# Leaving out semaphore waits that other waits of the same engine already imply, in a fused decoder layer

**Trace summary.** How to read it: one execution, slowest core, us unless ns; L and a number is a source line. 1 busy time by engine, 2 the same in 40 slices (tenths; PEclk the granted TensorE clock), 3 DMA queues, 4 the chain that set the end, 5 groups by cost and what they waited for, 6 DMA issues and landing times.

```text
span 236.6 us, 7747 instructions
## 1 busy us (share of the span) xinstructions
PE 212.4 (90%) x2168; PEld 175.7 (74%) x2169; DVE 184.7 (78%) x663; ACT 172.4 (73%) x663; POOL 161.1 (68%) x398
## 2 busy tenths in 40 slices
PE   7799586999899999999999999999999999998650
PEld 3588475879798878897899869699779987785220
DVE  3485267446888998769998979999889788899984
ACT  4899686696587788899868889879664886645350
POOL 5566456367565878887678788778558776758662
PEclk9999999799999999999999999999999999999996
DMA  4896565164505310253005140235452010000000
GB/s 113 240 285 166 145 148 138 39 158 126 133 5 147 100 53 2 47 145 106 0 15 136 29 124 3 68 114 141 112 147 72 5 48 4 14 0 10 13 22 22
DMA packets 33720, 20.09 MB, mean 85 GB/s; under 512 B 20496, under 2 KB 31248, under 8 KB 33680
## 3 DMA queue, kind: packets, MB, share of 16 engines
q1 hardware_dynamic: 32992, 19.35, 31.7%
q10 hardware_dynamic: 688, 0.26, 0.4%
HBM read 14.16 MB, written 5.24 MB: 82 GB/s over the span
## 4 chain that ended last, share of the span: by engine, by line
PE 52%; DMA 12%; SPq 10%; DVE 9%; issue 7%; POOL 6%; ACT 1%; DVEq 0%; POOLq 0%; ACTq 0%
PE ps L973 11%; PE ps L1056 6%; DMA qk_scratch<-qk_parts 5%; PE ps L926 5%; PE ps L848 5%; PE ps L937 5%; PE ps L995 4%; PE ps L904 4%; SPq L345 3%; DMA k_stack<-qk_scratch 3%; SPq L346 3%; DMA q_stack<-nmT 3%; PE ps L906 2%; DVE acc L2531 2%; PE ps L1036 1%
## 5 line engine op out<-in xcount | busy, mean ns | idle before, releaser
L2401 DVE TENSOR_REDUCE neg_max<-ps 128x4 f32<-128x512 f32 x64 | 43.2, 680 | 12.6 <-PE ps L906 12.0
L1719 ACT ACTIVATE probs<-ps 128x512 f32<-128x512 f32 x64 | 38.3, 603 | 6.8 <-PE ps L926 6.6
L973 PE MATMUL ps<-xT,guT 128*128 128x128 f32 x256 | 34.1, 277 | 0.1
L1056 PE MATMUL ps<-w_moe,y2T 128*128 128x512 f32 x64 | 33.0, 603 | 0.0
L973 PEld LDWEIGHTS ps<-xT,guT 128*128 128x128 f32 x256 | 31.2, 192 | 1.1 <-issue 0.8
L468 POOL TENSOR_TENSOR rs<-ms,neghalf 128x1 f32<-128x1 f32 x48 | 27.6, 576 | 4.0
L529 POOL TENSOR_SCALAR_AFFINE_SELECT probs<-probs 128x600 f32<-128x600 f32 x32 | 24.2, 756 | 9.0 <-ACT probs L1719 7.9
L468 POOL TENSOR_TENSOR lrs<-ve,neghalf 128x1 f32<-128x1 f32 x48 | 26.5, 552 | 4.0
L904 PE MATMUL ps<-k_stack,q_stack 125*128 125x128 bf16 x256 | 25.3, 222 | 4.1 <-DMA k_stack<-qk_scratch 4.1
L926 PE MATMUL ps<-q_stack,k_stack 128*128 128x128 bf16 x256 | 25.5, 223 | 3.4 <-DMA q_stack<-nmT 3.4
L904 PEld LDWEIGHTS ps<-k_stack,q_stack 125*128 125x128 bf16 x256 | 19.2, 100 | 9.0 <-issue 5.8
(11 more groups left out here) (154 smaller groups left out, 603.5 us busy)
## 6 DMA issues: line engine op xcount, KB each, us to landing
q_stack<-qk_scratch SPq DMA_DIRECT2D x48, 96.0 KB
k_stack<-qk_scratch SPq DMA_DIRECT2D x48, 96.0 KB
qk_scratch<-qk_parts SPq DMA_DIRECT2D x16, 192.0 KB, 2.4
ctx_sb<-in_ctx_dram SPq DMA_DIRECT2D x4, 256.0 KB, 4.2
qk_scratch<-qk_parts SPq DMA_DIRECT2D x16, 64.0 KB, 2.6
out_dram<-x_all SPq DMA_DIRECT2D x16, 64.0 KB, 1.6
x_all<-in_x_dram SPq DMA_DIRECT2D x2, 256.0 KB, 3.0
raw<-in_L_ffn_Wi_dram SPq DMA_DIRECT2D x1, 512.0 KB, 5.5
```

What stands on the lines that cost most here:

```text
L973: last = nc.tensor.matmul(view(fill, k)[:, n, :], guT[:, g, n * P:(n + 1) * P], xT[:, 1, b, :], start=True, stop=True)
L1056: nc.tensor.matmul(as_one(view(fill, k)), y2T[:, b, :], w_moe[:, 4 * n:4 * n + 4, :], start=True, stop=True).then_inc(S[("moe_m0_ps", "moe ...
L1719: nc.scalar.activation(probs[:, b, n, :, :], view("probs", 4 * k + n), ACT.Exp, scale=HD ** -0.5).then_inc(S["att_p"], 1)
L2401: nc.vector.tensor_reduce(neg_max[:, b, QUARTER * n:QUARTER * n + QUARTER], view("scores", 4 * k + n), AX_X, ALU.max, negate=True).then_in ...
```

**Old kernel.**

| what | value |
|---|---|
| three runs | 239.68, 241.13, 244.62 us |
| profiled execution | 238.44 us |
| its span, first to last instruction | 236.6 us |
| outside the span | 1.8 us |
| instructions | 7747 |
| busy share PE / DVE / ACT / POOL | 90 / 78 / 73 / 68% |
| mean granted TensorE clock | 0.984 |

**Reference program.**

```
x  = layernorm(x + block(x))
       block: x += min_gru(rmsnorm(x))            # linear recurrence over the 128 tokens
              x += sliding_attention(rmsnorm(x))  # 16 heads of width 8, causal
              x += glu_ffn(rmsnorm(x))            # width 512
x  = layernorm(x + cross_attention(x, ctx, ctx, mask))   # one head of width 128
x  = layernorm(x + moe(x))                        # 8 experts, the best 2 of a softmax
```

**Change tried.** In some sixty places a wait is left out, and nothing else is changed: no call, no order, no bank. What is left out is implied for every tile by other waits of the same engine. An example: `ffn_moments(k)` waited for `ffn_y1` of tile k - 2, which DVE itself writes, before it overwrote the mean and variance that this step reads. In `moe_experts` PE waited for `moe_xT` of tile k, though `moe_logits(k)`, which stands ahead of it in PE's list, has the same wait. `ffn_xT` is waited for by `ffn_gate` now, and no longer again by `ffn_up`.

The diff, cut to its core (the other places have the same form):

```diff
             def power(src, dst, ready, k, rsd, scale, eps, tmp, used):
 
-                after_all(pool, (ready, k + 1), (used, k - 1))
+                after(pool, ready, k + 1)
                 nc.gpsimd.tensor_scalar(tmp, src, scale, eps, ALU.mult, ALU.add).then_inc(S[rsd], 1)
...
             def att_values(k):
                 b = k % 2
-                after(pe, "max_v", k + 1)
                 after(pe, "att_kept", 2 * (k + 1))
                 bank_free(pe, "att_values", k)
...
                 if k == 0:
                     pe.wait_ge(S[("w_m0", "w_m1")[n]], 1)
-                after(pe, "moe_xT", k + 1)
                 bank_free(pe, fill, k)
...
             def xat_exp(k):
                 b = k % 2
                 after(act, "xat_sm", k + 1)
-                after(act, "xat_pT_ps", k - 1)
-                after(act, "xat_rd", k - 1)
...
             def gru_scan(k):
                 b = k % 2
                 after(dve, "gru_xs", k + 1)
                 after(dve, "gru_decay", k + 1)
-                after(dve, "gru_hT_ps", k - 1)
...
             def ffn_moments(k):
                 b = k % 2
-                after_all(dve, ("ffn_stats", k + 1), ("ffn_y1", k - 1))
+                after_all(dve, ("ffn_stats", k + 1))
                 nc.vector.bn_aggr(mv[:, 0, b, :], stats[:, 0, b, :]).then_inc(S["ffn_mv"], 1)
 
             def ffn_layernorm(k):
                 b = k % 2
-                after(dve, "xat_xT_ps", k - 1)
-                after(dve, "xat_y1b", k - 1)
                 layernorm_apply(0, k, b, z[:, 0, b, :], y1[:, b, :], "ffn_rs1", "ffn_y1")
...
                 after(dve, "xat_rd", k + 1)
                 after(dve, "xat_y_ps", k + 1)
                 after(dve, "xat_y1b", k + 1)
-                after(dve, "xat_y2", k - 1)
...
             def xat_layernorm(k):
                 b = k % 2
-                after(dve, "moe_xT_ps", k - 1)
                 after(dve, "moe_high", k - 1)
                 layernorm_apply(1, k, b, z[:, 1, b, :], y2[:, b, :], "xat_rs", "xat_y2")
...
             def moe_choose(k):
                 b = k % 2
-                after(dve, "moe_top", k + 1)
-                after(dve, "moe_c", k - 1)
                 nc.vector.memset(top[:, b, CHOSEN:EXPERTS], NO_LOGIT).then_inc(S["moe_pick"], 1)
...
             def moe_sum(k):
                 b = k % 2
                 after(dve, "moe_out", k - 1)
-                after_all(dve, ("moe_high", k + 1), ("moe_acc", 3 * k + 3))
+                after_all(dve, ("moe_high", k + 1))
```

More of the change, by code:

```diff
@@ L888, in v_project @@
                     pe.wait_ge(S["w_qkv"], 1)
-                after(pe, "qkv_xT", k + 1)
                 bank_free(pe, "v_project", k)
@@ L969, in ffn_hidden @@
                 b = k % 2
-                after(pe, "ffn_xT", k + 1)
                 bank_free(pe, fill, k)
@@ L979, in ffn_gate @@
                     pe.wait_ge(S["w_gate"], 1)
+                after(pe, "ffn_xT", k + 1)
                 ffn_hidden(k, "ffn_gate", 0, "ffn_gate_ps")
@@ L1022, in xat_scores @@
                 after(pe, "xat_xT", k + 1)
-                after(pe, "ctx_kv", k + 1)
                 bank_free(pe, "xat_scores", k)
@@ L1632, in squares, with normalize @@
                 nc.scalar.activation(junk[:, n, b, :], src, ACT.Square, accum_out=ss[:, n, b:b + 1]).then_inc(S[done], 1)
-            def normalize(k, src, n, rsd, done, used):
+            def normalize(k, src, n, rsd, done):
                 b = k % 2
-                after_all(act, (rsd, 2 * (k + 1)), (used, k - 1))
+                after(act, rsd, 2 * (k + 1))
                 nc.scalar.activation(xn[:, n, b, :], src, ACT.Copy, scale=rs[:, n, b:b + 1]).then_inc(S[done], 1)
@@ L1648, in gru_normalize @@
                 b = k % 2
-                normalize(k, x_all[:, k, :], 0, "gru_rs", "gru_xn", "gru_xT_ps")
+                normalize(k, x_all[:, k, :], 0, "gru_rs", "gru_xn")
             def gru_copy(k):
@@ L1662, in gru_tanh @@
                 after(act, "gru_gates_ps", k + 1)
-                after(act, "gru_xs", k - 1)
-                after(act, "gru_decay", k - 1)
                 gates = view("gru_gates", k)
@@ L1735, in ffn_squares @@
                 after(act, "att_x2", k + 1)
-                after(act, "ffn_rs", 2 * (k - 1))
                 squares(x1_all[:, k, :], 2, b, "ffn_ss")
@@ L1811, in moe_scale @@
                 after(act, "moe_c", k + 1)
-                after(act, "moe_pairs", k - 1)
                 for e in range(4):
@@ L2439, in ffn_out @@
                 after(dve, "ffn_x02", k + 1)
-                after(dve, "ffn_y1", k - 1)
                 nc.vector.tensor_tensor(z[:, 0, b, :], view("ffn_down", k)[:, 0, :], x02[:, b, :], ALU.add).then_inc(S["ffn_z"], 1)
@@ L2445, in ffn_stats @@
                 after(dve, "ffn_z", k + 1)
-                after(dve, "ffn_mv", k - 1)
                 nc.vector.bn_stats(stats[:, 0, b, :], z[:, 0, b, :]).then_inc(S["ffn_stats"], 1)
@@ L2470, in xat_reciprocal @@
                 after(dve, "xat_p", k + 1)
-                after(dve, "xat_z", k - 1)
                 nc.vector.reciprocal(xat_l[:, b, 1:2], xat_l[:, b, 0:1]).then_inc(S["xat_rd"], 1)
@@ L2485, in xat_stats @@
                 after(dve, "xat_z", k + 1)
-                after(dve, "xat_mv", k - 1)
                 nc.vector.bn_stats(stats[:, 1, b, :], z[:, 1, b, :]).then_inc(S["xat_stats"], 1)
@@ L2490, in xat_moments @@
                 b = k % 2
-                after_all(dve, ("xat_stats", k + 1), ("xat_y2", k - 1))
+                after_all(dve, ("xat_stats", k + 1))
                 nc.vector.bn_aggr(mv[:, 1, b, :], stats[:, 1, b, :]).then_inc(S["xat_mv"], 1)
@@ L2521, in moe_weights @@
                 after(dve, "moe_e", k + 1)
-                after(dve, "moe_z", k - 1)
                 nc.vector.reciprocal(moe_l[:, b, 1:2], moe_l[:, b, 0:1]).then_inc(S["moe_rd"], 1)
@@ L2534, in moe_mix @@
                 after(dve, "moe_m1_ps", k + 1)
-                after(dve, "moe_c", k + 1)
-                after(dve, "moe_z", k - 1)
                 term(4, 0, y2[:, b, :], "moe_acc")
@@ L2553, in moe_stats @@
                 after(dve, "moe_z", k + 1)
-                after(dve, "moe_mv", k - 1)
                 nc.vector.bn_stats(stats[:, 2, b, :], z[:, 2, b, :]).then_inc(S["moe_stats"], 1)
```

42 lines of the change are left out of this document (8 added, 34 removed).

**Outcome.** Change in run time: -1.0%.

The changed kernel took 238.82 us (median of 22 runs, 236.12 to 241.85), the kernel before 241.88 us (median of 22, 239.68 to 244.88) on the same chip. The ratio is 0.9896, with a 95% interval of 0.9867 to 0.9925: about 2.5 us faster, within the 2% band. The forecast was a gain of 0.8 us. Ratios here leave out disturbed executions, which the medians of all executions do not, so the two can differ: in the second measurement more than half of the executions of before are left out, and the plain medians (239.18 against 241.59 us) give 0.990.

A forecast was written before the change was run, and what follows sets the result against it. PE was taken to bound 60 to 205 us, DVE and handoffs the last 32 us, DMAs partly the start. Gains of 0.2 + 0.3 + 0.3 = 0.8 us took the 241.1 us median to 240.3 us, range 237.0 to 243.0 us.

The forecast's parts named there:

- named signs of being wrong: 60 to 205 us shorter by over 2 us, last stage by 2 or more, or a second 0.50 clock stretch before 205.
- picture of the middle stage: From 60 to 205 us PE is full, 142.7 of 145 us; faster other engines can give at most 2.3 us.
- Step 1, behind work: Wait instructions hide behind the preceding step; in DVE's last stage some show, 0.2 us taken of at most 2.5 us.
- short predecessors that the step named: A MEMSET or an accumulator reading is too short to cover a wait instruction, which can then cost about 0.05 us.
- Step 2, the real wait in a wait instruction: DVE's y norms after `lrs`: handoff of 0.12 us shortens to 0.03, or 0.06 to 0.12 with `xat_rs`; 0.3 us gained.
- Step 3, PE: 61 PE wait instructions go, mostly hidden by the sequencer running ahead; 0.3 us taken, a tenth of 3.1 us.
- Nothing on the path: Rival: no removed wait is on the path, so the time stays 241.1 us; chance 0.22.
- Wait instructions are paid in line: Rival: wait instructions cost in full where an engine was just released, 5.6 us gained, 235.5 us; chance 0.10.
- A second drop of the clock: Rival: PE stands longer for DMAs at the start and loses its clock again, 1.8 us slower, 242.1 us; chance 0.08.

The follow-up runs named there:

- the second measurement: The changed kernel run once more on another chip, against the kernel before: 239.18 against 241.59 us, ratio 0.9983 [0.9933, 1.0033].
- PE alone: The change's edits for PE only, all other engines as in the kernel before: 240.77 us, ratio 1.0008 [0.9962, 1.0054].
- DVE alone: The change's edits for DVE only, all other engines as in the kernel before: 238.03 against 240.42 us, ratio 0.9955 [0.9913, 0.9997].
- POOL held back in before: The kernel before with two waits added on POOL, keeping two POOL steps apart from two DVE steps: 239.85 against 241.59 us, ratio 0.999 [0.9943, 1.0037].
- after + waits on DVE: The changed kernel with three long-true waits added behind the first wait of nearly every DVE step: 245.04 against 239.93 us, ratio 1.0273 [1.0163, 1.0382].

**Why the prediction was right or wrong.**

**The total.** 238.8 us lay in the range of 237.0 to 243.0 and within 2%, as forecast with 0.89. The gain was somewhat under-sized: 0.8 us against 1.1 to 1.4 us in the traces (1.3 to 1.9 by the estimate without DMAs), 2.5 us in the first measurement and 0.4 us in the second. That the sum came this near is partly luck, since its three terms (0.2, 0.3 and 0.3 us) erred in opposite ways, as told below. None of the named signs of being wrong came: the last stage lost 0.5 to 0.6 us, not 2, and no second stretch with a clock of 0.50 turned up ahead of 205 us. Its picture of the middle stage lacked one thing, the score stacks: PE waited over 1 us for one in after.

**Step 1, behind work: right as mechanism, mis-sized.** Taken 0.2 us of at most 2.5, all in the last stage. The last 69 instructions of DVE lost 0.5 to 0.6 us in every kernel whose only change on DVE is that its waits are out. Half of this went at the short predecessors that the step named: reading the accumulator started 0.11 us behind the end of the step ahead of it in before (218.38 against 217.97 + 0.29) and 0.08 us ahead of it in after, the MEMSET another 0.10 us earlier. But such a gap is no price per wait instruction. 15 of the 16 accumulator reads had none in before either, and the one at 218.38 is there in each kernel that keeps DVE's waits. A third of the kind, 0.17 us of "issue" ahead of `x_all` at 150.69 us, goes as well, and also where only the order of the waits was changed. The rest of the 0.6 us is mostly `moe_sel`, which no longer meets POOL; the step had no term for that. What makes these single gaps, at fixed places of the list, stays open: no run tells it.

**Step 2, the real wait in a wait instruction: the handoffs came out as forecast, the gain from them did not.** After `lrs`, y follows in after at 190.57 (wait `ffn_rs1`, alone on the instruction) and at 200.90 us (`xat_rs`, still in a wait instruction, with `moe_high`):

```profile
189.99 0.55 POOL L468 TENSOR_TENSOR lrs<-ve,neghalf 128x1 f32<-128x1 f32 x1
...
200.25 0.55 POOL L468 TENSOR_TENSOR lrs<-ve,neghalf 128x1 f32<-128x1 f32 x1
```
```profile
190.57 0.76 DVE L2340 TENSOR_SCALAR y<-z,mv,lrs 128x128 f32<-128x128 f32 x1 [0.72 <-POOL lrs L468]
...
200.90 0.67 DVE L2340 TENSOR_SCALAR y<-z,mv,lrs 128x128 f32<-128x128 f32 x1 [0.71 <-POOL lrs L468]
```

0.03 us and 0.10 us, against 0.12 before: named as 0.03, and 0.06 to 0.12. But the 0.3 us that the step took are not in the total. Four y norms of after gained by the shorter handoff, 0.03 to 0.10 us each, and each gain was gone within seven instructions. For the norm at 190.57 us the trace tells why: POOL begins a long step just when it releases y, and y, starting earlier, meets more of it. It took 0.76 us, its like in before 0.66 us. A second thing was missing: `moe_c` and `z` (L2480) wait in the same way, and the step priced only norms. At `moe_c`, where the change leaves the wait as it is, putting the real wait first gained 16 times 0.07 us; that part of what handoffs can give lies outside this change.

**Step 3, PE: no gain seen.** 0.3 us was taken; PE alone measured 1.0008 [0.9962, 1.0054], which can't tell 0.3 us from nothing. In its trace DVE's list is level with that of before up to 170 us, within 0.1 us. Bursts of eight still take 1.06 us, and "issue" before transposes is still 3.1 us, as in the earlier trace rows:

```profile
123.10 1.06 PE L992 MATMUL ps<-outT,hidden 128*128 128x128 f32 x8
```
```profile
PEld ps L847 <- issue: 3.1, 11, 0.5
```

A tenth of the bound, because PE is idle for a tenth, was no argument; the size stays open.

**The rivals.** *Nothing on the path* (0.22) falls by the traces: every kernel with only DVE's waits out has a shorter stretch than those that keep them, and DVE alone measured 0.9955 [0.9913, 0.9997]. By launch times alone after's second ratio would leave it open. *Wait instructions are paid in line* (0.10) falls as stated, 5.6 us: the added ones cost 10 ns each on DVE and nothing that shows on ACT and POOL, far under the 50 to 100 ns that "Advanced Engine Details and Errata" of the Trainium skill, section "Miscellaneous Facts", gives for reading a semaphore; the 0.07 us that a real wait costs more in a wait instruction lies within it. *A second drop of the clock* did not come with the change: one stretch of 3.4 us at 0.50 ahead of 205 us in before (from 41.5 us) and in after (from 32.3 us). Other runs had two in a row, also ones with every wait in place on DVE (6.8 us from 42.4 us with POOL held back in before), so nothing ties it to the change.

**What to carry to other kernels.**

Put the wait that comes true last on the instruction itself, and ask of every handoff in the trace whether it takes 0.03 or 0.1 us; here that gave at least as much in before as leaving the waits out, and some 1 us more on top of it. Most implied waits cost nothing, being behind work; they can pay where the step ahead is very short or where they stand between the real wait and its step. Count what the following steps take back. Compare traces by the same instruction, behind the part of the program that DMAs disturb, before believing a span, and look for waits on DMAs in what is left.

**What the runs showed of the hardware.**

- On DVE a step starts 22 to 26 ns after its release if the wait stands on the instruction, also with wait instructions ahead of it, and mostly 91 to 97 ns after it if the wait sits in a wait instruction with one semaphore. The y norms with two in it took 125 to 127 ns (131.29, 188.97 and 199.43 us of before), but `gru_h` and `z` with two only 78 to 90. With three more wait instructions behind the one with the real wait it was 384 to 391 ns (after + waits on DVE).
- A DVE step with two operands in SBUF took 0.58 instead of 0.17 us, and 0.73 instead of 0.27 us, beside POOL steps of 0.72 and 0.75 us. What DVE steps took beyond the usual of their kind, where it is over 15%, sums to 5.0 us in before and 5.6 us in after: these long durations move and do not go. That all of them met POOL is not shown.
- With 855 wait instructions more on ACT and 419 more on POOL, DVE's stretch took 160.92 and 160.42 us against 160.86 in after: they cost nothing that the traces show.
- A BN_AGGR of 0.18 us hides no pair of wait instructions: the next step started 0.18 us after its start instead of 0.10.
